# Weight scales fetched in one or two transfers, and multiplied onto the codes by GpSimd

### What does this kernel compute?

```python
def step(state, inp):                       # state-space block, both layers
    d, b, c, u = inp
    dA = jnp.exp(d[..., None] * A)
    state = state * dA + (d * u)[..., None] * b[:, None, :]
    y = jnp.einsum('bdn,bn->bd', state, c)
    return (state, y)
...
# second layer's feed-forward block: 3 matrices (gate, up, down), 256 x 2048 each
vals = NVFP4_LUT[idx]                       # idx: the 4-bit codes
vals = vals.reshape(N, K // block, block) * scales[:, :, None]
...
gelu = jnp.tanh(0.7978845608028654 * (gate + 0.044715 * gate ** 3)) * gate * 0.5 + gate * 0.5
inter = gelu * up
out = jnp.einsum('tn,hn->th', inter, Wd)
```

### What was edited?

The scales of a chunk are fetched by one transfer (gate and up) or two (down) in place of eight. VectorE stops after the codes; a new step scale.c on GpSimd multiplies them by the scales. The factor 64 leaves the product: it goes into the scale of the Gelu activation, and 4096 into the gain of the last block. VectorE's unpacking waits for deq_done of the chunk before, which GpSimd now signals. The order tables of TensorE, ScalarE, GpSimd and VectorE are made anew; that of the sync queue stays. The lines of the new GpSimd and VectorE tables that show it:

```diff
 "gpsimd":
-        split.42 rsqrt.3.1 split.43 split.44 dsplit.4.0 split.45 dsplit.4.1 split.46 dsplit.4.2 split.47 dsplit.4.3
...
+        out.113-115 split.34 split.35 out.116-117 scale.10 split.36 out.118-119 rsqrt.3.0 out.120-121 scale.7 split.37
+        out.122 split.38 out.123-124 scale.11 split.39 out.125-127 split.40 split.41 split.42 rsqrt.3.1 split.43
...
 "vector":
-        deq.7 unit.120-121 input.122 deq.11 scan.122 mul.3.11 unit.123 input.124 mul.3.12 scan.124 unit.125 input.126
-        mul.3.13 scan.126 unit.127 chain.3.1.gate mul.3.14 chain.3.1.x mul.3.15 chain.3.1.lo mul.4.0 post.3.1
...
+        chain.3.0.gate unit.119 mul.3.9 input.120 chain.3.0.x scan.120 unit.121 deq.7 input.122 chain.3.0.lo mul.3.10
+        scan.122 unit.123-124 deq.11 mul.3.11 unit.125-126 mul.3.12 unit.127 mul.3.13 chain.3.1.gate mul.3.14
+        chain.3.1.x mul.3.15 chain.3.1.lo mul.4.0 post.3.1 dsplit.4.0 mul.4.1 dsplit.4.1 mul.4.2 dsplit.4.2 mul.4.3
```

The code:

```diff
                     p_in = packed[2 * cc * P:2 * (cc + 1) * P, :].rearrange("(t p) h -> p t h", p=P)
                     sp.dma_start(pk[:, :].rearrange("p (t h) -> p t h", t=2), p_in).then_inc(ld_q, 16)
 
-                for g in range(P // 16):
-                    part = slice(16 * g, 16 * g + 16)
-                    if m < 2:
-                        sp.dma_start(qs[part, :], s_in[g:g + 1, :].broadcast_to([16, QC])).then_inc(ld_q, 16)
-                    else:
-                        s_in = scale[16 * cc:16 * cc + 16, :].rearrange("(t g) h -> g t h", t=2)
-                        sp.dma_start(qs[part, :].rearrange("p (t h) -> p t h", t=2),
-                                     s_in[g:g + 1, :, :].broadcast_to([16, 2, H])).then_inc(ld_q, 16)
+                if m < 2:
+                    sp.dma_start(qs[:, :], s_in.unsqueeze(1).broadcast_to([P // 16, 16, QC])).then_inc(ld_q, 16)
+                else:
+                    for t in range(2):
+                        s_in = scale[16 * cc + t * 8:16 * cc + t * 8 + 8, :]
+                        sp.dma_start(qs[:, t * H:(t + 1) * H], s_in.unsqueeze(1).broadcast_to([P // 16, 16, H])).then_inc(ld_q, 16)
 
             work = {"rows": write_rows, "spread": spread, "w13": load_w13, "w2": load_w2, "context": context, "chunk": load_chunk,
                     "gates": write_gates, "gate": spread_gates}
@@ -860,7 +858,7 @@
                 if k <= 2:
                     nc.scalar.activation(thf[0:rows, :], U1[0:rows, :], ACT.Silu).then_inc(th_ready, 1)
                 else:
-                    nc.scalar.activation(thf[:, :], U1[:, :], ACT.Gelu_apprx_tanh).then_inc(th_ready, 1)
+                    nc.scalar.activation(thf[:, :], U1[:, :], ACT.Gelu_apprx_tanh, scale=64.0).then_inc(th_ready, 1)
 
             def post(k, st):
                 if st:
@@ -923,6 +921,28 @@
                                                   wr[:, fi % RW, 0, a, 0:rows].bitcast(F32), ALU.subtract)
                 ins.then_inc(wlo_ready, 1)
 
+            def scale(c):
+
+                m, cc = divmod(c, MLP // QC)
+                n = deq_order.index(c)
+                pool.wait_ge(code_ready, n + 1)
+                if c == GU:
+                    pool.wait_ge(wlo_ready, 2 * T0)
+                if c == GU // 2 + 1:
+                    pool.wait_ge(dn_done, 2 * T0)
+                codes = qy[:, :].bitcast(F8).rearrange("p (n b) -> p n b", b=2)
+                for par in range(2):
+                    if m < 2:
+                        at = slice(cc * QC, (cc + 1) * QC)
+                        dst = wG[:, par, at] if m == 0 else wU0[:, par, :] if cc == 0 else wU1[:, par, at.start - QC:at.stop - QC]
+                        src, by = codes[:, :, par], qs[:, :]
+                    else:
+                        dst = wD[:, 2 * cc:2 * cc + 2, par, :]
+                        src = codes[:, :, par].rearrange("p (t h) -> p t h", t=2)
+                        by = qs[:, :].rearrange("p (t h) -> p t h", t=2)
+                    ins = nc.gpsimd.tensor_tensor(dst, src, by, ALU.mult)
+                ins.then_inc(deq_done, 1)
+
             def dsplit(k, t):
 
                 pool.wait_ge(vhi_ready, t + 1)
@@ -941,7 +961,7 @@
                     pool.wait_ge(dn_done, fi - 1)
                 nc.gpsimd.tensor_tensor(act_t[0:r, fi % 2, :], thf[0:r, :], cbs[0:r, fi % 2, :], ALU.mult).then_inc(act0_ready, 1)
 
-            work = {"fold": fold, "out": scan, "split": split, "dsplit": dsplit, "mul": mul, "rsqrt": rsqrt}
+            work = {"fold": fold, "out": scan, "split": split, "dsplit": dsplit, "mul": mul, "rsqrt": rsqrt, "scale": scale}
             for what, *at in steps("gpsimd"):
                 work[what](*at)
 
@@ -966,6 +986,7 @@
                         ins = nc.vector.tensor_scalar(dd[:, ly, j, :], id_sb[:, :], ev[:, ly, j, DD:DD + 1], None, ALU.mult)
                 ins.then_inc(dd_ready, 1)
                 dve.wait_ge(tg_ready, 1)
+                nc.vector.tensor_scalar(tg[:, 3:4], tg[:, 3:4], 4096.0, None, ALU.mult)
                 link(nc.vector.tensor_scalar(tg[:, 0:2], tg[:, 0:2], 0.5, None, ALU.mult))
 
             def prep(ph, st):
@@ -1156,31 +1177,16 @@
 
                 m, cc = divmod(c, MLP // QC)
                 n = deq_order.index(c)
-                if c == GU:
-                    dve.wait_ge(wlo_ready, 2 * T0)
-                if c == GU // 2 + 1:
-                    dve.wait_ge(dn_done, 2 * T0)
-                dve.wait_ge(ld_q, (1 + P // 16) * 16 * (n + 1))
+                if n:
+                    dve.wait_ge(deq_done, n)
+                dve.wait_ge(ld_q, 16 * sum(2 if d < GU else 3 for d in deq_order[:n + 1]))
                 two = pk[:, :].rearrange("p (n b) -> p n b", b=2)
                 low, high = pk[:, 0:QC // 2], qy[:, :]
                 link(nc.vector.scalar_tensor_tensor(high, two[:, :, 1], 16, two[:, :, 0], ALU.logical_shift_left, ALU.bitwise_or))
                 link(nc.vector.scalar_tensor_tensor(high, high, 4, high, ALU.logical_shift_left, ALU.bitwise_or))
                 nc.vector.tensor_scalar(low, high, 0x08080808, 4, ALU.bitwise_and, ALU.logical_shift_left)
                 link(nc.vector.tensor_scalar(high, high, 0x07070707, 2, ALU.bitwise_and, ALU.logical_shift_left))
-                link(nc.vector.tensor_tensor(high, high, low, ALU.bitwise_or))
-                codes = qy[:, :].bitcast(F8).rearrange("p (n b) -> p n b", b=2)
-                for par in range(2):
-                    if m < 2:
-                        at = slice(cc * QC, (cc + 1) * QC)
-                        dst = wG[:, par, at] if m == 0 else wU0[:, par, :] if cc == 0 else wU1[:, par, at.start - QC:at.stop - QC]
-                        src, by = codes[:, :, par], qs[:, :]
-                    else:
-                        dst = wD[:, 2 * cc:2 * cc + 2, par, :]
-                        src = codes[:, :, par].rearrange("p (t h) -> p t h", t=2)
-                        by = qs[:, :].rearrange("p (t h) -> p t h", t=2)
-                    ins = nc.vector.scalar_tensor_tensor(dst, src, 64.0, by, ALU.mult, ALU.mult)
-                ins.then_inc(deq_done, 1)
-                dve.wait_ge(deq_done, n + 1)
+                nc.vector.tensor_tensor(high, high, low, ALU.bitwise_or).then_inc(code_ready, 1)
 
             work = {"prep": prep, "input": inputs, "scan": scan, "z": z, "chain": chain, "gw": routing, "route": route, "mul": mul,
                     "dsplit": dsplit, "post": post, "deq": deq}
```

More of the change, by code:

```diff
@@ L121 @@
     "tensor": """
[L122 to L141, removed]
@@ L142 @@
-        down.4.8 up.4.10 down.4.9 up.4.11 down.4.10 up.4.12 down.4.11 up.4.13 down.4.12 up.4.14 down.4.13 up.4.15
-        down.4.14 down.4.15 post.4.1
+        prep.0.in0 prep.0.in1 fold.0 fold.1 fold.2 fold.3 fold.4 prep.0.x prep.0.dt0 prep.0.dt1 sum.0-9 prep.1.in0
+        prep.1.in1 sum.10 prep.1.x sum.11-12 prep.1.dt0 sum.13-14 prep.1.dt1 sum.15 keep.13-20 chain.0.0.T sum.16-21
+        keep.21-22 chain.0.0.nT keep.23-24 sum.22-23 keep.25-26 sum.24-25 keep.27-28 sum.26-27 keep.29-30 sum.28-29
@@ new lines @@
+        keep.31-32 sum.30 chain.0.0.logits sum.31 keep.33 chain.0.1.T sum.32 keep.34 sum.33 chain.0.1.nT sum.34
+        chain.0.1.logits up.1.0 sum.35 route.1.1 sum.36 up.1.1 prep.2.in0 sum.37-39 prep.2.in1 sum.40-42 down.1.0
+        sum.43 up.1.2 sum.44 prep.2.x up.1.3 sum.45-47 down.1.1 chain.1.0.T up.1.4 down.1.2 prep.2.dt0 up.1.5 sum.48
+        down.1.3 prep.2.dt1 up.1.6 chain.1.0.nT sum.49 down.1.4 sum.50-53 up.1.7 sum.54-55 down.1.5 up.1.8
+        chain.1.0.logits sum.56-58 down.1.6 sum.59-60 down.1.7 sum.61 up.1.9 sum.62 down.1.8 sum.63 up.1.10 down.1.9
@@ new lines @@
+        chain.1.1.T sum.64-66 up.1.11 chain.1.1.nT down.1.10 sum.67 up.1.12 chain.1.1.logits up.2.0 down.1.11 sum.68
+        down.1.12 route.2.1 up.2.1 post.1.1 sum.69-72 prep.3.in0 down.2.0 up.2.2 down.2.1 sum.73 up.2.3 sum.74
+        prep.3.in1 sum.75-76 down.2.2 up.2.4 sum.77-79 prep.3.x up.2.5 chain.2.0.T down.2.3 sum.80 up.2.6 prep.3.dt0
```

(117 more changed lines are left out.)

### Where does the old version spend its time?

How to read it: one execution, slowest core, us unless ns; L and a number is a source line. 1 busy time by engine, 2 the same in 40 slices (tenths; PEclk the granted TensorE clock), 3 DMA queues, 4 the chain that set the end, 5 groups by cost and what they waited for, 6 DMA issues and landing times. The chain is left out here.

```text
span 534.0 us, 5774 instructions
## 1 busy us (share of the span) xinstructions
PE 474.5 (89%) x1556; PEld 281.9 (53%) x1556; DVE 426.6 (80%) x635; ACT 363.7 (68%) x634; POOL 307.8 (58%) x293
## 2 busy tenths in 40 slices
PE   8358987779999989989999997999999589999994
PEld 5112444445456554554565554556665256788882
DVE  4687999898898999988999999879898695444442
ACT  4984694256899976858878967759976352555551
POOL 3146656455788556846866876748463564444540
PEclk9778998869999999999999997999999999999999
DMA  4367564421545444223543531313332410100001
GB/s 151 103 221 227 176 214 123 129 69 53 176 129 152 126 120 129 94 62 118 167 130 120 181 108 51 106 61 96 125 98 80 135 57 1 39 1 1 2 0 39
DMA packets 34564, 55.73 MB, mean 104 GB/s; under 512 B 5562, under 2 KB 11626, under 8 KB 34532
## 3 DMA queue, kind: packets, MB, share of 16 engines
...
HBM read 54.00 MB, written 1.35 MB: 104 GB/s over the span
## 5 line engine op out<-in xcount | busy, mean ns | idle before, releaser
L914 POOL TENSOR_TENSOR hC<-hs,rows_bc 128x512 f32<-128x512 f32 x128 | 167.0, 1311 | 91.8 <-DVE hs L1042 52.8
L611 PE MATMUL U<-xT,wr 128*128 128x512 f32 (+1 forms) x696 | 189.4, 421 | 4.7 <-DVE act_t L1141 2.3
L611 PEld LDWEIGHTS U<-xT,wr 128*128 128x128 f32 (+1 forms) x696 | 131.0, 190 | 52.9 <-issue 16.7
L548 PE MATMUL Y<-hC,id_sb 128*128 128x512 f32 x256 | 133.4, 632 | 26.9 <-POOL hC L914 26.4
L1042 DVE TENSOR_TENSOR_SCAN hs<-dA,BU 128x512 f32<-128x512 f32 x112 | 136.1, 1215 | 7.1 <-ACT dA L771 1.4
L771 ACT ACTIVATE dA<-delta,nA 128x255 f32<-128x255 f32 x256 | 111.4, 498 | 41.7 <-DVE hs L1042 41.1
L677 ACT ACT_TABLE_LOAD x83 | 106.5, 1283 | 2.2 <-PEq L1248 0.7
L548 PEld LDWEIGHTS Y<-hC,id_sb 128*128 128x128 f32 x256 | 47.6, 197 | 83.7 <-POOL hC L914 51.3
L1033 DVE TENSOR_TENSOR BU<-DU,rows_bc 128x512 f32<-128x512 f32 x112 | 77.9, 696 | 8.3 <-DMA rows_bc<-rows 1.3
L646 PE MATMUL DN<-act_t,w_sb 128*128 128x512 f32 (+1 forms) x168 | 81.1, 607 | 1.5 <-issue 1.2
L922 POOL TENSOR_TENSOR wr<-w_sb,wr 128x512 fp32r<-128x512 f32 (+2 forms) x50 | 53.1, 1062 | 10.9 <-ACT wr L839 10.0
...
## 6 DMA issues: line engine op xcount, KB each, us to landing
rows_bc<-rows SPq DMA_DIRECT2D x128, 256.0 KB, 3.5
...
```

The lines of the kernel that those rows point to most:

```text
L548: nc.tensor.matmul(Y[:, :], id_sb[:, :], hC[:, u % RC, :, :], start=False, stop=(n == DS - 1)).then_inc(y_done, 1)
L611: mm = nc.tensor.matmul(bank[0:rows, :], wr[:, fi % RW, w, 2 * which + hk, 0:rows], xT[:, k % 2, v, hk, :], start=(hk == 0 and n == 0), st ...
L914: nc.gpsimd.tensor_tensor(hC[:, u % RC, :, :], hs[:, u % RH, :, :], rows_c, ALU.mult).then_inc(hc_ready, 1)
```

### How fast was the old version?

| | before |
|---|---|
| median of 3 runs | 534.94 us (534.24 to 535.85) |
| profiled execution: its time, its span | 535.83 us, 534.0 us |
| busy TensorE, VectorE | 474.5 us (89%), 426.6 us (80%) |
| busy ScalarE, GpSimd | 363.7 us (68%), 307.8 us (58%) |
| the sync queue's issues of scale transfers | 96, of 0.42 us each as a rule |

### Did it help?

The edit saved 4.2% of the run time.

The changed kernel took 511.62 us (median; 511.48 to 513.11) beside 534.59 us (533.14 to 535.85) for the kernel before: a ratio of 0.9578, 95% interval 0.9547 to 0.9608, or 23.0 us less.

A forecast was written before the change was run, and what follows sets the result against it. VectorE was taken to pace the kernel from about 40 to 430 us, TensorE the last 100 us. Gross gain about 26 us less 9 us given back: net 17 us, so 518 us, 8 times in 10 between 509 and 529 us.

The forecast's parts named there:

- VectorE paces the run up to the last scan, TensorE behind it: Whole kernel: VectorE sets the pace from about 40 to 430 us; the last 100 us are TensorE's, with nothing added there.
- 16.6 us of products leave VectorE: Scale products on VectorE: 22 of the 24 took 15.3 us, so removing all saves about 16.6 us.
- the way to 540 us: GpSimd's strict order holds up finished scans at scale steps; 31 us of products fully exposed against 26 saved; slower: chance 0.08.
- One or two issues save about 3 us per chunk, and 9 or 10 of the 13.7 us of waiting go by that: First unpacking step of a chunk: fewer scale-transfer issues than eight remove 9 or 10 of VectorE's 13.7 us wait.
- The remade lists were booked as a cost, 4 us behind the last scan: New order lets scans run about one tile further ahead of TensorE, guessed to move about 4 us behind the last scan.
- GpSimd gives back 3 us: GpSimd's 24 added products, 31 us mostly in idle time; some delay the product Y sums and row ring need: 3 us.
- stretching 2 us: VectorE operations run longer beside a busier GpSimd, a guessed cause, costing another 2 us.

### Why was the prediction right in its outcome and wrong in some steps?

The main cause of the 23 us (534.59 to 511.62 us): the remade order lists ask for nine of the twelve chunks of weights one to three scans later, when the load has landed, and with VectorE no longer waiting there, the scale products that it lost shorten the run nearly one for one (21.2 us of work, 18.8 us of time). With these unpacking steps, and the scale steps with them, put back to earlier places in the new lists, the kernel took 541.72 us, more than the 536.54 us of the kernel before beside it, and VectorE waited 23.7 us for scales in place of 1.7. Step by step from the kernel before, the new transfers alone went from 535.03 to 539.25 us, the new lists with the product still on VectorE (and one chunk unpacked five scans later) to 530.41, and the move of the product to 511.62: +4.2, -8.8 and -18.8 us. Under the old lists the same move gave nothing (539.25 to 539.81 us), at the places for the scale steps that were tried.

- **VectorE paces the run up to the last scan, TensorE behind it: held for the kernel before, and in part after.** The scans end 29.3 us earlier, and 5.1 us come back behind them, where 4 were forecast. VectorE's work still counts in the changed kernel, as the 18.8 us of the products show. But TensorE is nearly full there too: from 280 to 360 us it is busy for 79.7 of 80 us (75.5 before), and from 233 us on the chain of waits is TensorE's almost alone.
- **16.6 us of products leave VectorE: held, but only under the new lists.** There the move was worth 18.8 us; under the old ones VectorE's 19.9 us less of work turned into 18.5 us more of waiting, so the step lacked a condition. GpSimd's scale steps waited 31.0 us for codes there, beside 8.1 us in the changed kernel. Its strict order holding up other work, which the prediction named as the way to 540 us, may be part of that; it was not separated.
- **One or two issues save about 3 us per chunk, and 9 or 10 of the 13.7 us of waiting go by that: this step failed.** The transfers alone left 13.8 us of waiting and cost 4.2 us, and eight transfers put back into the changed kernel took 511.65 us beside 511.62. It took the eight issues (3.7 us) for the price of the load and expected one transfer to fly as short as a small one, 1.92 us; the one transfer took 5.7 us, so that the load, from the issue of its codes, stayed at 6.2 us beside 5.7. It also read eight issues ahead of the last small transfer where seven stand: the 1.92 us begin with the eighth. The wait did fall by 12.0 us, but through the lists: with the new lists and the product still on VectorE it was 0.2 us.
- **The remade lists were booked as a cost, 4 us behind the last scan: this step missed most of what they do.** Against the old lists they were worth 8.8 us with the product on VectorE (539.25 to 530.41 us) and 28.2 us with it on GpSimd (539.81 to 511.62 us).
- **GpSimd gives back 3 us, stretching 2 us: too little, by what could be seen.** The first two unpacking operations on VectorE grew from 15.3 to 21.4 us in all, 6 us rather than 2. But they take 22.4 us too with the new lists and the product on VectorE, so it is not the moved product that stretches them: in six chunks of the changed kernel the first of them ended 0.28 us after a GpSimd operation that ran beside it. Doing the products twice on GpSimd cost 14.1 us for 28.0 us of its work, so its idle time took up about half of that second helping and not nearly all. What the first helping cost was not measured by itself.

The forecast of 518 us lies 6.4 us above the 511.62 measured. That it came so near is in part luck: it gave the fall of the wait to the transfers, and the size, 9 or 10 us beside 12.0, happened to be near. It also lacked a gain of the lists: VectorE's idle time other than for scales fell by 5.7 us up to the last scan, where the forecast had only losses.

One thing is open: the new lists differ in many more places than the unpacking. Putting that back was enough to lose everything; whether moving it alone within the old lists would have been enough to gain it was not tried.
